# Order of VectorE's node work, of ScalarE's squares, and the place of a row scaling, in a four-layer graph network kernel

**Trace summary.** The page is one execution under the profiler, slowest core; times in us unless marked ns, Lnnn a source line. Parts: engine busy times, 40 slices in busy tenths (PEclk is TensorE's granted clock), DMA queues, the critical chain, the costliest instruction groups (busy, mean ns, idle before and its releaser), DMA issues. The chain is left out here.

```text
span 6838.1 us, 128579 instructions
## 1 busy us (share of the span) xinstructions
PE 4546.7 (66%) x24989; PEld 3610.3 (53%) x24990; DVE 4298.1 (63%) x13250; ACT 2399.9 (35%) x6867; POOL 4184.7 (61%) x4446
## 2 busy tenths in 40 slices
PE   5776776669779966536776765566666666346567
PEld 3555555558668755435555554344444444235445
DVE  6877775347446524863677788666666666665358
ACT  2655565337541056305210542111111111022149
POOL 7777771015675656657554677677777777357730
PEclk9888887999889976558999887577777777677679
DMA  2222224769779856977898578422222222134358
GB/s 55 79 73 73 74 75 146 224 204 384 263 240 354 296 183 200 319 245 210 271 303 264 185 229 237 141 70 70 70 69 70 70 70 70 43 96 113 84 190 288
DMA packets 631225, 1145.01 MB, mean 167 GB/s; under 512 B 126508, under 2 KB 135236, under 8 KB 630724
## 3 DMA queue, kind: packets, MB, share of 16 engines
q1 hardware_dynamic: 328484, 599.11, 26.2%
q0 software_dynamic: 133280, 236.29, 13.6%
q10 hardware_dynamic: 169344, 308.36, 13.2%
HBM read 650.35 MB, written 492.93 MB: 167 GB/s over the span
## 5 line engine op out<-in xcount | busy, mean ns | idle before, releaser
L522 PE MATMUL agg_bank<-agg_msgs,agg_onehot 128*128 x7840 | 1376.3, 333 | 761.3 <-DVE agg_onehot L467 628.8
L522 PEld LDWEIGHTS agg_bank<-agg_msgs,agg_onehot 128*128 128x128 f32 x7840 | 1206.5, 236 | 968.0 <-issue 966.2
L385 POOL DMA_INDIRECT agg_msgs<-near,agg_rows x1176 | 1211.0, 1030 | 559.2 <-issue 312.9
L467 DVE TENSOR_TENSOR agg_onehot<-iota,rel 128x512 f32<-128x512 f32 x1176 | 810.1, 689 | 852.4 <-PE agg_bank L522 407.0
L566 ACT ACTIVATE agg_kept<-agg_bank 128x512 f32<-128x512 f32 x392 | 234.1, 597 | 1347.6 <-PE agg_bank L522 1271.4
L385 POOL DMA_INDIRECT agg_msgs<-y,agg_rows x392 | 402.7, 1027 | 233.2 <-PE agg_bank L522 128.1
L382 POOL DMA_INDIRECT agg_weight<-weights,agg_rows x392 | 410.2, 1047 | 117.3 <-issue 102.8
L1509 POOL DMA_INDIRECT mlp_xs<-in_x,mlp_rows x392 | 406.8, 1038 | 116.7 <-issue 115.8
L1830 POOL DMA_INDIRECT by_source<-score_line,score_places x392 | 390.7, 997 | 127.1 <-issue 118.6
L522 PE MATMUL agg_bank<-agg_weighted,agg_onehot 128*128 x1568 | 319.5, 375 | 221.6 <-DVE agg_onehot L467 200.9
L1509 POOL DMA_INDIRECT mlp_xd<-in_x,mlp_rows x392 | 391.4, 999 | 116.1 <-issue 112.2
(11 more groups left out here) (358 smaller groups left out, 11769.1 us busy)
## 6 DMA issues: line engine op xcount, KB each, us to landing
sums<-agg_kept ACTq DMA_DIRECT2D x490, 256.0 KB, 2.3
agg_first<-start ACTq DMA_DIRECT2D x294, 256.0 KB
messages<-mlp_m SPq DMA_DIRECT2D x98, 256.0 KB, 2.1
agg_first<-in_x ACTq DMA_DIRECT2D x98, 256.0 KB, 3.0
agg_msgs<-messages SPq DMA_DIRECT2D x98, 256.0 KB
l_z<-sums SPq DMA_DIRECT2D x98, 256.0 KB, 4.7
x<-l_o POOLq DMA_DIRECT2D x98, 256.0 KB, 5.1
near<-l_near_o SPq DMA_DIRECT2D x98, 256.0 KB
```

Source lines behind the costliest of these rows:

```text
L385: pool.indirect_dma_start(msgs[:, j, :], None, table[:, :], bass.IndirectOffsetOnAxis(ap=rows[:, third, j:j + 1], axis=0)).then_inc(sm[f"g ...
L467: nc.vector.tensor_tensor(onehot[:, j, :, :], k.iota[:, 0:P].unsqueeze(1).to_broadcast([P, Q, P]), k.rel[:, ds(i * (4 * Q) + j * Q, Q)].un ...
L522: t.matmul(bank[:, column[q], :], onehot[:, j, q, :], messages[:, slot[q], :], start=False, stop=True, skip_group_check=True)\
```

**Timings so far.**

| | before |
|---|---|
| median of three runs | 6812.83 us (6809.7 to 6831.06) |
| the profiled execution: its own time, its span | 6839.71 us, 6838.1 us |
| busy share: PE, DVE, ACT, POOL | 66%, 63%, 35%, 61% |
| agg3: copies of turned rows (L1010), first and last start | 3285.9 and 3737.2 us, 98 of them |
| agg1: `start_o` sums (L765), first and last start | 2006.4 and 2404.0 us, 98 of them |
| agg2 from 2440 to 2560 us: POOL busy, granted clock, DMA share | 68.75 us (72 instructions), 0.67, 0.53 |
| agg4 from 3900 to 4050 us: DVE busy, DMA share | 123.00 us, 0.67 |

**Task.**

```python
edge_index = jnp.stack([src, dst])
x = _layernorm(x + _L0_gnn_ref(x, edge_index, edge_weight, ...), axis=-1)
x = _layernorm(x + _L1_gnn_ref(x, edge_index, W_self1, W_neigh1, b1, W_self2, W_neigh2, b2), axis=-1)
x = _layernorm(x + _L2_gnn_ref(x, edge_index, W1, b1, W2, b2), axis=-1)
x = _layernorm(x + _L3_gnn_ref(x, edge_index, edge_attr_8, ...), axis=-1)

# L1, used twice: a mean over the edges into a node
agg = jax.ops.segment_sum(h[src], dst, num_segments=n_nodes)
return h @ W_self + (agg / jnp.maximum(deg, 1.0)[:, None]) @ W_neigh + b
# L2, used twice: norm = rsqrt(deg)[src] * rsqrt(deg)[dst], loops included
h = x @ W
return jax.ops.segment_sum(h[src] * norm[:, None], dst, num_segments=num_nodes) + b
```

**Patch.** In `GcnProducts` VectorE now copies the turned rows ahead of its other node steps; floor and keep change places behind it. ScalarE no longer squares a group between emptying and refilling a bank: it empties, refills, stores, loads, and then squares the emptied rows from SBUF, with a sink of two halves and a semaphore `squared` of its own, on which `RowNormalise` now waits. The initial rows of agg2 are multiplied by the degree where they are made, in a further VectorE pass of `MeanProducts` beside agg1, and agg2 fills its banks with one plain copy per group.

```diff
@@ aggregate, ScalarE: fill
                     if before is not None:
                         act.wait_ge(sm[f"before{u}"], loads * 16)
-                    if first_scale is not None:
-                        for q in range(Q):
-                            last = a.activation(bank[:, u * Q + q, :], first[:, u, q, :], ACT.Copy, scale=first_scale[:, ds(g * Q + q, 1)])
-                        last.then_inc(sm["ready"], 1)
-                    elif before is not None:
+                    if before is not None:
                         a.activation(to, first[:, u, :, :], ACT.Copy).then_inc(sm["ready"], 1)
@@ aggregate, ScalarE: empty
                         act.wait_ge(sm[f"written{u}"], i * 16)
+                        if squares is not None:
+                            act.wait_ge(sm["squared"], g - (BANKS - 1))
                     act.wait_ge(sm["summed"], act.value_load(k.done_i[0:1, ds(g, 1)], min_val=1, max_val=STEPS + SHIFT))
 ...
-                    if squares is not None:
-                        for q in range(Q):
-                            last = a.activation(square_sink[:, q, :], bank[:, u * Q + q, :], ACT.Square, accum_out=squares[:, ds(g * Q + q, 1)])
                     last.then_inc(sm["emptied"], 1)
                     act.wait_ge(sm["emptied"], g + 1)
 ...
                     if before is not None and (not last_round or g + 2 * BANKS < GROUPS):
                         act.wait_ge(sm["ready"], g + (BANKS + 1))
                         load_first(g + 2 * BANKS, u)
+                    if squares is not None:
+                        if not isinstance(g, int) or g >= 2:
+                            act.wait_ge(sm["squared"], g - 1)
+                        for q in range(Q):
+                            last = a.activation(square_sink[:, u % 2, q, :], kept[:, u, q, :], ACT.Square, accum_out=squares[:, ds(g * Q + q, 1)])
+                        last.then_inc(sm["squared"], 1)
@@ MeanProducts
-            sp.wait_ge(sm["added"], g + 1)
+            sp.wait_ge(sm["scaled"], g + 1)
             sp.dma_start(rows_of(self.start2, g), self.start_o[:, u, :, :]).then_inc(sm[f"start_out{u}"], 16)
 ...
+        def scale(i, u):
+            g = i * DEEP + u
+            dve.wait_ge(sm["added"], g + 1)
+            v.tensor_tensor(self.start_o[:, u, :, :], self.start_o[:, u, :, :], k.degree[:, ds(g * Q, Q)].unsqueeze(2).to_broadcast([P, Q, C]), ALU.mult)\
+             .then_inc(sm["scaled"], 1)
 ...
-            for lag, what in ((2, copy), (4, keep)):
+            for lag, what in ((2, copy), (4, keep), (4, scale)):
@@ RowNormalise
-                dve.wait_ge(self.emptied, b * DEEP + width // Q)
+                dve.wait_ge(self.squared, b * DEEP + width // Q)
@@ GcnProducts, VectorE
-            for lag, what in ((6, keep), (4, floor), (2, copy), (6, add)):
+            for lag, what in ((2, copy), (4, floor), (6, keep), (6, add)):
@@ program
-        aggregate(nc, k, "agg2", near2, k.src_row, sums, before=start2, first_scale=k.degree, beside=normalise, squares=k.squares)
+        aggregate(nc, k, "agg2", near2, k.src_row, sums, before=start2, beside=normalise, squares=k.squares)
```

More of the change, by code:

```diff
@@ L281, in tensor, with aggregate @@
         pe.wait_ge(self.sm["built"], 1)
-def aggregate(nc, k, name, table, rows_of_edges, out, before=None, scale=None, tally=None, weights=None, floor=False, beside=None, first_scale=None, squares=None):
+def aggregate(nc, k, name, table, rows_of_edges, out, before=None, scale=None, tally=None, weights=None, floor=False, beside=None, squares=None):
     BLOCKS, REST = ET // RING, ET % RING
@@ L297, in aggregate @@
     sm = phase(nc, name, [f"gathered{j}" for j in range(loads)] + [f"written{u}" for u in range(BANKS)] + [f"before{u}" for u in range(BANKS)]
-               + [f"weight{u}" for u in range(RING // Q)] + ["rows", "pass_pool", "pass_dve", "arrived", "hot", "tallied", "tally_c", "tally_to_pe", "tally_offset", "onehot", "summed", "zeros", "cleared", "ready", "emptied", "weighted"])
+               + [f"weight{u}" for u in range(RING // Q)] + ["rows", "pass_pool", "pass_dve", "arrived", "hot", "tallied", "tally_c", "tally_to_pe", "tally_offset", "onehot", "summed", "zeros", "cleared", "ready", "emptied", "weighted", "squared"])
     with ExitStack() as ctx:
@@ L321, in aggregate @@
         if beside is not None:
-            beside.allocate(nc, ctx, out, [sm[f"written{u}"] for u in range(BANKS)], sm["emptied"])
+            beside.allocate(nc, ctx, out, [sm[f"written{u}"] for u in range(BANKS)], sm["squared"])
         if squares is not None:
-            square_sink = sb("square_sink", [P, Q, C])
+            square_sink = sb("square_sink", [P, 2, Q, C])
         def quads(eng, body, node_step, lag, close=None):
@@ L660, in __init__, with allocate @@
         self.sm = phase(nc, "l1p", ["w", "centred0", "centred1"] + [f"{s}{u}" for s in ("rows", "own", "near_out", "start_out") for u in range(DEEP)]
-                        + ["turned", "copied", "near", "self", "kept", "added"])
-    def allocate(self, nc, ctx, sums, summed_up, emptied):
+                        + ["turned", "copied", "near", "self", "kept", "added", "scaled"])
+    def allocate(self, nc, ctx, sums, summed_up, squared):
         def sb(nm, shape, dt=F32):
@@ L795, in __init__, with allocate @@
                         + ["bias", "centred", "root", "out", "plain"])
-    def allocate(self, nc, ctx, sums, summed_up, emptied):
+    def allocate(self, nc, ctx, sums, summed_up, squared):
         def sb(nm, shape, dt=F32):
             return ctx.enter_context(nc.sbuf_tensor(f"{self.name}_{nm}", shape, dt))
-        self.sums, self.summed_up, self.emptied = sums, summed_up, emptied
+        self.sums, self.summed_up, self.squared = sums, summed_up, squared
         self.z, self.o = sb("z", [P, DEEP, Q, C]), sb("o", [P, DEEP, Q, C])
```

**Effect.** Run time went down by 1.2%.

The median falls from 6811.34 us to 6733.2 us (four runs each). The ratio after to before is 0.988, with a 95% interval of 0.9854 to 0.9905: 78 us by the medians, 65 to 99 us by the interval. The profiled executions are 108 us apart, since the one of before was 28 us above its median.

The account below looks back on a forecast made before the run. VectorE-TensorE waits bound agg3, with transfers the next limit; refill waits bound agg2, with gathers next. Terms -38 (agg3) - 25 (agg2) - 4 (agg4) + 2 (agg1) = -65 us, giving 6748 us, range 6715 to 6785.

Parts of the forecast that it names:

- agg2, forecast 25 us: agg2: VectorE waits 90.9 us for a bank's refill; the bank comes back about 2.5 us sooner per group, gaining 25 us.
- the gathers' limit: agg2: GpSimd's gathers become the limit; 72 of about 1.3 us with issue are 94 us of the first 120 us.
- agg4, forecast 4 us: agg4: the same squares as agg2 leave the refill's path, but VectorE is busier there; gain 4 us.
- agg3, forecast 38 us: agg3's node work: copy first lets TensorE turn the next rows during VectorE's other passes; up to 46 us, 38 taken.
- the next limit: agg3's node work: transfers, 308 GB/s there against 343 in agg1, allow 4.2 us per step instead of 4.65.
- agg1, forecast a loss of 2 us: agg1's node work: one more 0.69 us VectorE pass per step, VectorE 66% busy under full transfers; 2 us lost.
- The way to the other side: agg3 already held by 94% busy transfers, agg1's loop 0.4 us out of step in 98 steps: about 6835 us; slower 0.04.

**Why the prediction was right in the total and wrong in its terms.**

The forecast was a gain of 65 us, made of 38 us in agg3, 25 us in agg2, 4 us in agg4 and a loss of 2 us in agg1. The kernel gained 78 us by the medians (65 to 99 us by the interval of the ratio 0.988), so total and sign held. The terms did not: agg3's node work gave 25.7 us, agg2's first half (from the last node pass before it to its first normalised rows) 52.8 us, agg4's first half 14.0 us, agg1 nothing that can be measured. That the total came near is partly luck: agg3 was forecast 12 us too high, agg2 and agg4 together 38 us too low.

**Main cause of the gain.** ScalarE's turn at a group was what held agg2's first half. From one emptying to the next it took 4.23 us in the kernel before and takes 3.32 us now (medians over the stage), for two reasons: one plain refill of 601 ns for four scaled copies of 356 ns, and squares that run while the instruction stream reads the step count for the next group into a register, where issue work had left the engine idle for 0.95 to 1.76 us ahead of every emptying. A gap of about 0.66 us behind each refill is left. With the squares moved alone the stage fell from 292.6 to 265.0 us, with the scaling moved alone to 258.0 us, with both to 239.8 us. The second cause is VectorE's new order in agg3, told below.

TensorE's granted clock in agg2's first half rose along with this, from 0.70 to 0.81, and its matmuls there were busy for 155.6 us instead of 178.7 us. How much of the 52.8 us that gave was not tested; agg4's first half gained its 14.0 us at a clock of 0.88 before and 0.87 after.

**agg2, forecast 25 us: the mechanism was half right, the size less than half.** The prediction saw the refill coming back 2.5 us sooner, a matter of latency, and missed that ScalarE's own time was the limit. The refill does end sooner, by 1.8 us (1.21 us after the start of the emptying, 3.01 us before; medians). But with the refill as early as now (1.23 us) and the stream made to wait for the squares, agg2's first half took 269.7 us, while with the scaling moved alone, where the refill ends at 2.26 us, it took 258.0 us: earliness is not what pays. The size went wrong where the gathers' limit was worked out: 94 us for the first 120 us, and then nothing for the rest of a stage of 292.6 us. Over all of the stage the kernel before shows the gathers' own time: 178.6 us of gathering and 46.0 us of issue, and 59.4 us in which they waited for TensorE:

```profile
L385 POOL DMA_INDIRECT agg_msgs<-near,agg_rows x179 | 178.6, 998 | 106.7 <-PE agg_bank L522 59.4 <-issue 46.0 <-DMA agg_msgs<-near,agg_rows 1.2
```

Those 59.4 us were the room; 52.8 us of it were taken, and the gathers now wait 7.3 us for TensorE. That gathers become the limit fits these numbers but is not shown: ScalarE, too, now begins 44 of 66 emptyings without a gap, so either may hold the stage.

**agg4, forecast 4 us, measured 14.0 us.** It was taken as held by VectorE, which was 82% busy between 3900 and 4050 us; the last 35 us of that stretch are node work already, and over the first half VectorE was 75% busy (199.77 of 266.5 us). It has the same squares and the same gap ahead of an emptying as agg2. Before (3750 to 4015 us) and then after (3660 to 3911 us):

```profile
ACT agg_kept L566 <- PE agg_bank L522: 81.6, 49, 8.0
...
ACT agg_kept L566 <- issue: 25.3, 17, 1.7
```

```profile
ACT agg_kept L564 <- PE agg_bank L522: 33.4, 23, 7.9
```

Before, 64 of these 66 gaps were 1.2 to 1.8 us long, whichever of the two the profile names; after, 38 of 66 emptyings have none. Moving the squares alone brought the first half from 266.5 to 252.0 us. With the squares moved but waited for, it took 274.1 us and the turn 3.83 us (3.78 us before, 3.23 us now): without the issue work hidden nothing of the gain is left, and the prediction did not have that step.

**agg3, forecast 38 us, measured 25.7 us.** The mechanism was right: with the copy first, TensorE's 121.7 us of waiting for it and VectorE's 98.3 us of waiting for the last product are all but gone (0.6 and 4.3 us), and the new order alone brought the stage from 462.9 to 439.3 us. The step that failed is the next limit. The prediction took it from the fullest transfers seen elsewhere (343 GB/s, 4.2 us per step); the stage stopped at 437.2/98 = 4.46 us per step and 310 GB/s. The transfers were not full but late: the queue that loads the rows to be turned waits for VectorE's add before each load of other rows, and TensorE now waited 56.2 us for its rows. With those other loads one step later the stage took 418.8 us, with the same bytes, and TensorE waited 0.8 us for its rows. Part of the gain also came back as new gaps on VectorE, 23.2 us of issue ahead of the copy and 12.0 us in which the add waits for the pass now directly ahead of it. In the program the copy now stands right behind a register read of the next quad's needs, the kind of gap that the squares hide on ScalarE; that this read makes the gap was not tested.

**agg1, forecast a loss of 2 us.** VectorE's extra pass of 696 ns per step cost nothing that can be told from noise: the node work took 402.9 us after, 407.8 us with the scaling moved alone, 405.5 us before; the eight profiles give 399.9 to 407.8 us with the pass (five) and 401.6 to 405.5 us without it (three). A loss of 2 us is within that spread. VectorE went from about 62% to 78% busy there.

**The way to the other side** was agg3 already held by its 94% busy transfers, with agg1's loop losing 0.4 us in each of 98 steps. It did not happen: agg1 lost nothing that can be measured, agg3 gained 25.7 us and, once its loads were in time, moved 324 to 341 GB/s in its first 230 us. The time of 6835 us given for that way does not follow from its terms either: 39 us lost and the 29 us forecast for agg2 and agg4 gained make about 6823 us.

**What to carry to other kernels.**

Where an engine stands idle only for issue work, put work that is not urgent, already queued, ahead of the register reads that make the gap; the same squares cost 22 to 30 us more per stage when the stream waited for them. Look at the lengths of such gaps and not only at the name that the profile gives: equal gaps of 1.2 us were put down to issue and to TensorE in turn. A limit that the next engine sets is to be summed over the whole stage, from its busy time and its issue time, and what it waits for the old bottleneck (59.4 us here) was close to what could be gained (52.8 us). A high DMA share is not yet a limit: look at whether the awaited load was late because of what stands ahead of it in its queue.

**What the runs showed that was not expected.**

The two parts on ScalarE overlap less than one would think of one bottleneck: 27.6 and 34.6 us alone, 52.8 us together. The transfers' share of 0.94 at 310 GB/s in agg3's node work left room for 0.98 at 341 GB/s in the first 115 us of the same stage with the same bytes. And cutting 192 KB of some 1,380 KB per step (an estimate: 310 GB/s for 4.45 us) from agg3's loads took the stage to 416.2 us, little more than asking for the rows one step earlier did (418.8 us).
